# Macaron block in one kernel: inverse root moved to GpSimd, normalising shared with ScalarE, and a new order of work between the stages

**Profile.** The page is one execution under the profiler, slowest core; times in us unless marked ns, Lnnn a source line. Parts: engine busy times, 40 slices in busy tenths (PEclk is TensorE's granted clock), DMA queues, the critical chain, the costliest instruction groups (busy, mean ns, idle before and its releaser), DMA issues.

```text
span 564.0 us, 8517 instructions
## 1 busy us (share of the span) xinstructions
PE 524.9 (93%) x3052; PEld 395.9 (70%) x3052; DVE 440.1 (78%) x931; ACT 219.7 (39%) x339; POOL 104.4 (19%) x98
## 2 busy tenths in 40 slices
PE   5779999996879999999999999999999998999996
PEld 4569999995656565656566555656578777999995
DVE  7689989888676869777877879697654649898987
ACT  1544444442253443344344344443410434444442
POOL 5564335400040000000000000000060005343410
PEclk9899999999897999999999999999999989999999
DMA  8911111000000000000000000000030001112002
GB/s 265 414 41 38 56 37 37 1 2 1 1 0 2 0 1 0 1 2 1 1 0 1 1 1 1 0 2 1 0 122 29 1 0 39 37 56 57 0 0 77
DMA packets 9249, 18.68 MB, mean 33 GB/s; under 512 B 1280, under 2 KB 3328, under 8 KB 9088
## 3 DMA queue, kind: packets, MB, share of 16 engines
q1 hardware_dynamic: 8928, 18.22, 9.6%
q10 hardware_dynamic: 288, 0.02, 0.0%
HBM read 17.20 MB, written 1.05 MB: 32 GB/s over the span
## 4 chain that ended last, share of the span: by engine, by line
PE 85%; DVE 8%; ACT 4%; issue 2%; DMA 0%; POOL 0%; SPq 0%; DVEq 0%
PE ps L227 20%; PE ps L228 18%; PE ps L229 18%; PE ps L531 12%; PE ps L547 6%; PE ps L631 5%; PE ps L503 3%; DVE x L896 2%; PE ps L506 1%; DVE m_lo L902 1%; ACT pr L743 1%; PE ps L364 1%; PE ps L406 1%; DVE xT_lo L845 1%; DVE xn L838 1%
## 5 line engine op out<-in xcount | busy, mean ns | idle before, releaser
L743 ACT ACTIVATE pr<-ps 128x1024 f32<-128x1024 f32 (+1 forms) x96 | 78.1, 814 | 139.3 <-PE ps L229 138.6
L896 DVE SCALAR_TENSOR_TENSOR x<-ps,g_now,x 128x256 f32<-128x256 f32 x256 | 105.9, 474 | 16.6 <-PE ps L229 16.5
L300 POOL TENSOR_TENSOR w_hi<-w_raw,ones 128x512 fp32r<-128x512 f32 x36 | 38.6, 1072 | 377.0 <-DMA w_raw<-in_ffn 249.9
L227 PE MATMUL ps<-w_hi,m_hi 128*128 128x256 f32 x288 | 81.6, 283 | 7.0 <-DVE m_lo L902 7.0
L229 PE MATMUL ps<-w_hi,m_lo 128*128 128x256 f32 x288 | 81.5, 283 | 0.0
L228 PE MATMUL ps<-w_lo,m_hi 128*128 128x256 f32 x288 | 81.4, 283 | 0.0
L531 PE MATMUL ps<-pr,vv 128*64 128x512 f32 (+3 forms) x384 | 72.7, 499 | 7.1 <-ACT oT L749 7.1
L674 ACT CAST m_hi<-mm 128x512 fp32r<-128x512 f32 x72 | 44.8, 622 | 58.6 <-PE ps L229 58.4
L668 ACT ACTIVATE mm<-ps 128x512 f32<-128x512 f32 x72 | 43.1, 598 | 60.7 <-PE ps L229 56.7
L902 DVE TENSOR_TENSOR m_lo<-mm,m_hi 128x512 fp32r<-128x512 f32 x72 | 64.3, 895 | 0.9
L227 PEld LDWEIGHTS ps<-w_hi,m_hi 128*128 128x128 f32 x288 | 54.9, 191 | 11.4 <-DVE m_lo L902 6.3
(11 more groups left out here) (124 smaller groups left out, 914.7 us busy)
## 6 DMA issues: line engine op xcount, KB each, us to landing
w_raw<-in_ffn SPq DMA_DIRECT2D x36, 256.0 KB, 2.6
wo<-in_wo SPq DMA_DIRECT2D x1, 2048.0 KB, 12.9
x<-in_x SPq DMA_DIRECT2D x8, 128.0 KB, 2.7
out<-x SPq DMA_DIRECT2D x8, 128.0 KB, 1.9
uq<-in_uq SPq DMA_DIRECT2D x1, 512.0 KB, 6.0
uk<-in_uk SPq DMA_DIRECT2D x1, 512.0 KB, 6.8
qr<-in_qr SPq DMA_DIRECT2D x1, 512.0 KB, 7.6
qs<-in_qs SPq DMA_DIRECT2D x1, 512.0 KB, 8.2
```

The source lines that it names most:

```text
L227: nc.tensor.matmul(o, ah, bh, start=start, stop=False, skip_group_check=True)
L300: nc.gpsimd.tensor_tensor(w_hi[:, slot, :], w_raw[:, slot, :], ones[:, 0:1].to_broadcast([P, EW]), ALU.mult).then_inc(w_cut[f], 1)
L743: nc.scalar.activation(pr[:, g % NPB, :, 0:w], ps[g % 2][:, :, 0:w], ACT.Exp, scale=SCALE).then_inc(exp_done, 1)
L896: nc.vector.scalar_tensor_tensor(out=x[:, t, :], in0=unit_out(m, b), scalar=0.5 if j is None else g_now[:, t, j:j + 1], in1=x[:, t, :], op ...
```

**Old kernel.**

- median of 3 runs: 566.22 us (565.78 to 567.12)
- the profiled execution: 565.84 us, span 564.0 us
- mean granted TensorE clock: 0.985
- TensorE busy (PE): 524.9 us, 93%
- VectorE busy (DVE): 440.1 us, 78%
- ScalarE busy (ACT): 219.7 us, 39%
- GpSimd busy (POOL): 104.4 us, 19%
- chain that ended last, by engine: PE 85%, DVE 8%, ACT 4%, issue 2%

**Reference program.**

```python
# x: (1024 tokens, 256); e: 2 shared experts, 16 routed experts of width 128
def layernorm(x): return (x - mean(x)) / sqrt(var(x) + 1e-5)

def ffn(x):
    shared = sum_e gelu(x @ Wsh_up[e]) @ Wsh_down[e]
    probs = softmax(x @ W_router); gate = probs where in the top 2, else 0
    routed = sum_e (gelu(x @ Wrt_up[e]) * gate[:, e]) @ Wrt_down[e]
    return shared + routed

def attn(x):                      # 16 heads, 128 content + 64 rotary columns
    c_Q, c_KV = x @ W_DQ.T, x @ W_DKV.T          # 64 columns each
    q = [c_Q @ W_UQ.T, rope(c_Q @ W_QR.T)]; k = [c_KV @ W_UK.T, rope(x @ W_KR.T)]
    w = softmax(causal(clip(q @ k.T, -80, 80)) / sqrt(192))
    return (w @ (c_KV @ W_UV.T)) @ W_O.T

x = x + 0.5 * ffn(layernorm(x))
x = x + attn(layernorm(x))
x = x + 0.5 * ffn(layernorm(x))
```

**Change tried.** The inverse root becomes one power on GpSimd, with the negated mean and the product of the two made beside it. Odd tiles (and all four of the first half of the attention norm) are normalised by ScalarE as `Identity(x * rstd + shift)`, the others by VectorE. Transposes of a half go to two PSUM pairs, four banks, so none waits for the split of the tile two before it; other buffers are moved to fit. At the start the second half's norm stands before the first GELU, and the first shared expert's two halves come first there. At the join to attention the filler is gone, `make_b`, the projections, the first scores and the transposes of the values stand in another order and the values are made in two halves; tables of ScalarE are touched early by one-column operations. Before the second feed-forward its filler is gone and the first down product stands before the second half's transposes. The filler at the start is 12 and 3 products, was 16. The last routed block makes the attention norm's first statistics one unit earlier.

```diff
-FIRST = [(j, half) for half in range(2) for j in range(E_SH)]
+FIRST = ([(j, half) for j in range(E_SH) for half in range(2)], [(j, half) for half in range(2) for j in range(E_SH)])
...
-WARM = 16
+WARM = 12
...
+def on_scalar(l, t):
+
+    return t % 2 == 1 or (l == 1 and t < HT)
...
-        def tr_ps(t):
-            return ps[3][:, t % 2, 0:D]
+        def tr_ps(l, t):
+            pair = {(0, 0): (3, 0), (0, 1): (1, 3), (1, 0): (3, 0), (1, 1): (3, 1), (2, 0): (2, 3), (2, 1): (3, 1)}[l, t // HT]
+            return ps[pair[t % HT // 2]][:, t % 2, 0:D]
...
-        first_pair_ps = [(ps[3][:, 0, :], ps[3][:, 1, :]), (ps[0][:, 0, :], ps[3][:, 1, :]),
-                         (ps[1][:, 0, :], ps[1][:, 1, :]), (ps[2][:, 1, :], ps[1][:, 1, :])]
+        first_pair_ps = [(ps[0][:, 0, :], ps[0][:, 1, :]), (ps[2][:, 0, :], None),
+                         (ps[3][:, 1, :], ps[2][:, 0, :]), (ps[3][:, 0, :], None)]
...
+            def inverse_roots(l, half):
+
+                w = slice(half * HT, (half + 1) * HT)
+                pool.wait_ge(ln[l]["mean_ready"], half + 1)
+                nc.gpsimd.tensor_scalar(minus_mean[:, w], mv[:, w, 0], -1.0, None, ALU.mult)
+                pool.wait_ge(ln[l]["var_ready"], half + 1)
+                nc.gpsimd.tensor_tensor(rstd[:, w], rs_a[:, w], minus_half[:], ALU.pow).then_inc(ln[l]["rstd_ready"], 1)
+                pool.wait_ge(ln[l]["rstd_ready"], half + 1)
+                nc.gpsimd.tensor_tensor(shift[:, w], minus_mean[:, w], rstd[:, w], ALU.mult
+                                        ).then_inc(ln[l]["shift_ready"], 1)
+
+            pool.wait_ge(consts, 5)
+            inverse_roots(0, 0)
+            inverse_roots(0, 1)
...
             experts_loop(0)
+            inverse_roots(1, 0)
+            inverse_roots(1, 1)
+            pool.wait_ge(ln[1]["shift_ready"], 2)
...
             experts(1)
+            inverse_roots(2, 0)
+            inverse_roots(2, 1)
             experts_loop(1)
...
-                    pe.wait_ge(ln[l]["xn_ready"], t + 1)
-                    if t >= 2:
-                        pe.wait_ge(ln[l]["xlo_ready"], t - 1)
+                    pe.wait_ge(ln[l]["xn_by_scalar" if on_scalar(l, t) else "xn_by_vector"], normalised(l, t))
+                    if t >= HT and (l > 0 or t >= HT + 2):
+                        pe.wait_ge(ln[l]["xlo_ready"], 2 if l == 0 else HT)
+                    if l == 1 and t == 2:
+                        pe.wait_ge(fs[0]["x_done"], in_x(NU - 1))
+                    if l == 1 and t == HT + 2:
+                        pe.wait_ge(b_used, 1)
...
-                pe.wait_ge(ln[2 * f]["xlo_ready"], HT)
-                shared_up(0)
-                shared_up(1)
-                if f == 1:
-
-                    warm(WARM // 2, ps[0][:, 0, 0:P])
-                norm_T(2 * f, HT, NT)
-                pe.wait_ge(ln[2 * f]["xlo_ready"], NT)
-                pe.wait_ge(wr_split, 1)
-                logits_T(0)
-                logits_T(1)
-                shared_up(2)
-                down(0, 0, FIRST[0][0])
+                def shared_down(n):
+                    down(n, n % 2, FIRST[f][n][0])
+
+                if f == 0:
+                    pe.wait_ge(ln[0]["xlo_ready"], HT)
+                    shared_up(0)
+                    pe.wait_ge(ln[0]["xlo_ready"], NT)
+                    shared_up(1)
+                    pe.wait_ge(wr_split, 1)
+                    logits_T(0)
+                    logits_T(1)
+                    shared_up(2)
+                    shared_down(0)
+                else:
+                    pe.wait_ge(ln[2]["xlo_ready"], HT)
+                    shared_up(0)
+                    shared_up(1)
+                    shared_down(0)
+                    norm_T(2, HT, NT)
+                    shared_down(1)
+                    pe.wait_ge(ln[2]["xlo_ready"], NT)
+                    logits_T(0)
+                    logits_T(1)
+                    shared_up(2)
 
                 pe.wait_ge(s["lT_ready"], 2)
...
+                    if g == 0:
+                        pe.wait_ge(v_ready, 1)
+                        pe.wait_ge(qs_done, 2)
+                    if g == 2 * KB:
+                        pe.wait_ge(v_ready, 2)
...
+                norm_T(1, 0, HT)
+                pe.wait_ge(fs[0]["x_done"], in_x(NU))
                 make_b(0)
-                norm_T(1, 0, HT)
                 pe.wait_ge(kvq_split, 1)
                 project(0)
-                pe.wait_ge(fs[0]["x_done"], in_x(NU))
-                make_b(1)
-                pe.wait_ge(alo_ready, 2)
-                warm(WARM, ps[2][:, 1, 0:P])
                 norm_T(1, HT, NT)
 
-                pe.wait_ge(ln[1]["xlo_ready"], NT)
                 pe.wait_ge(qr_split, 3)
+                pe.wait_ge(kr_ready, 1)
                 pe.wait_ge(cq_ready, 1)
                 unit(0, 0, *first_pair_ps[0])
-                pe.wait_ge(kr_ready, 1)
                 unit(0, 1, *first_pair_ps[1])
                 project(1)
+                make_b(1)
                 pe.wait_ge(ql_done, 2)
                 pe.wait_ge(klo_ready, 1)
                 pe.wait_ge(fhi_ready, 2)
                 pe.wait_ge(flo_ready, 2)
                 scores(0)
+                pe.wait_ge(kr_ready, 2)
+                scores(1)
+                pe.wait_ge(b_used, 2)
+                turn_values(0)
                 pe.wait_ge(cq_ready, 2)
-                pe.wait_ge(kr_ready, 2)
                 unit(0, 2, *first_pair_ps[2])
+                pe.wait_ge(v_ready, 1)
                 unit(0, 3, *first_pair_ps[3])
...
+                        if p == 0 and j == 1:
+                            pe.wait_ge(qs_done, 3)
+                            turn_values(1)
...
             warm(WARM, ps[0][:, 0, 0:P])
             norm_T(0, 0, HT)
+            warm(WARM // 4, ps[2][:, 0, 0:P])
+            norm_T(0, HT, NT)
...
+                    if on_scalar(l, t):
+                        sc.wait_ge(ln[l]["shift_ready"], half + 1)
+                        if t >= HT:
+                            sc.wait_ge(ln[l]["xT_done"], t - HT + 1)
+                        nc.scalar.activation(xn[:, t % HT, :], x[:, t, :], ACT.Identity, bias=shift[:, t:t + 1],
+                                             scale=rstd[:, t:t + 1]).then_inc(ln[l]["xn_by_scalar"], 1)
...
             def attention():
+                normalise_tokens(1, 0)
...
+                norm_hi(1, 0)
                 take_b(0)
-                norm_hi(1, 0)
+                nc.scalar.activation(spare[:], ones[:, 0:1], ACT.Exp)
+                normalise_tokens(1, 1)
                 queries_high(0)
-                take_b(1)
                 norm_hi(1, 1)
                 keys_high(0)
                 high(0, 0)
                 high(0, 1)
                 queries_high(1)
+                take_b(1)
+                expo(0)
+                expo(1)
...
+            sc.wait_ge(consts, 5)
+            nc.scalar.activation(spare[:], ones[:, 0:1], ACT.Gelu)
+            for half in range(2):
+                normalise_tokens(0, half)
+                norm_hi(0, half)
...
-                var, r, a = mv[:, w, 1], rstd[:, w], rs_a[:, w]
-                step(nc.vector.tensor_scalar(a, var, EPS, None, ALU.add))
-                step(nc.vector.tensor_scalar(r.bitcast(I32), a.bitcast(I32), -0.5, float(RSQRT_MAGIC), ALU.mult,
-                                             ALU.add))
-                for _ in range(NEWTON):
-                    step(nc.vector.scalar_tensor_tensor(out=var, in0=r, scalar=-0.5, in1=r, op0=ALU.mult,
-                                                        op1=ALU.mult))
-                    step(nc.vector.tensor_tensor(var, var, a, ALU.mult))
-                    step(nc.vector.scalar_tensor_tensor(out=r, in0=var, scalar=1.5, in1=r, op0=ALU.add,
-                                                        op1=ALU.mult))
+                    ins = nc.vector.bn_aggr(mv[:, t, :], bst[:, t, :])
+                ins.then_inc(ln[l]["mean_ready"], 1)
+                ve.wait_ge(ln[l]["mean_ready"], tiles[0] // HT + 1)
+                nc.vector.tensor_scalar(rs_a[:, w], mv[:, w, 1], EPS, None, ALU.add).then_inc(ln[l]["var_ready"], 1)
...
+                if f == 0:
+                    low(0, 0)
+                    low(1, 1)
+                    router_1()
+                    low(2, 2)
+                    router_2()
+                    low(3, 3)
+                    accumulate(2, 2, 0)
+                    router_3()
+                else:
+                    low(0, 0)
+                    normalise_tokens(2, 1)
+                    low(1, 1)
+                    norm_low(2, HT, NT)
+                    accumulate(1, 1, 0)
+                    low(2, 2)
+                    router_1()
+                    low(3, 3)
+                    router_2()
+                    router_3()
+                low(4, 4)
+                accumulate(3, 3, 1)
...
-                        if last and m == 2 * RING - 2:
```

(108 more changed lines are left out.)

51 lines of the change are left out of this document (22 added, 29 removed).

**After the run.** Change in run time: -3.3%.

The changed kernel takes 547.39 us (median of 4, 546.60 to 549.24) against 566.67 us on the same chip: a ratio of 0.9669, 95% interval 0.9646 to 0.9691, that is 19.3 us less by the medians. The profiled execution, the slowest of the four, took 549.24 us, span 547.5 us, 16.5 us less than the profiled one of before; differences between the two traces add up to this smaller number.

A forecast was written before the change was run, and what follows sets the result against it. The prediction took TensorE, busy 93% of the span, as the bound. It summed 5 + 4.5 + 0.7 = 10.2 us of savings, so 566.2 becomes about 556 us, range 549 to 562.

The forecast's parts named there:

- 5 us at the start: At the start: faster inverse root, shared normalisations and the second half transposed before the first GELU is awaited give about 5 us.
- 4.5 us at the join to attention: Between first feed-forward and attention: filler, table load and two TensorE waits sum to 8.9 us, of which 4.5 us counted.
- 0.7 us before the second feed-forward: Before the second feed-forward: TensorE is not starved, removed filler gives perhaps 0.5 to 1 us, entered as 0.7.
- filler 3.77: Between first feed-forward and attention: 32 filler products take 3.77 us on the chain and go away.
- table load 1.28: At the join: a 1.28 us ACT operation without an operand stands before the first exponential and is moved earlier.
- waits 1.8 and 2.0: At the join: TensorE waits 1.8 us for the last sum and 2.0 us for the values' copy.
- The discount: At the join: 8.9 us cut to 4.5, as part turns into other waits for VectorE's and ScalarE's rotations and high and low parts.
- The rival named in the prediction: Three norms: slow GpSimd power delays each 3 us, less filler lowers the clock for 4 us; 569 us, slower 0.07.
- for which I had given about 3 us: At the start: GpSimd's power takes perhaps 1 us for about 2, and normalisations on ScalarE may return about 2 us.
- where I had given 2.5: At the start: second half transposed before the first GELU is awaited, about 2.5 us back of a 3.8 us gap.
- The feared side: GpSimd's slow power and its queue, which also cuts weights, delay norms and first weights; 569 us, chance of slower 0.07.

**Why the prediction had the side right and the size wrong.**

The forecast was 556 us (549 to 562) from a sum of 5 us at the start, 4.5 us at the join to attention and 0.7 us before the second feed-forward. The kernel took 547.39 us, 19.3 us less than 566.67 (ratio 0.9669).

**Main cause: the join from the first feed-forward to attention became 14.6 us shorter (42.7 to 28.1 us in the traces), because work of VectorE and ScalarE that stood in front of TensorE's operands went or was moved, and the filler products there went.** TensorE's idle time in it fell by 6.4 us, its filler of 3.8 us went, and the remaining products took 4.3 us less at a mean granted clock of 0.97 in place of 0.90. Undoing single parts in the changed kernel shows what carried it. With the attention norm's inverse root and all its tiles back on VectorE the kernel took 553.36 us (6.0 us more), with the second score step back behind the rotary units 552.31 us (4.9 us more), with the filler back 552.17 us (4.8 us more by the medians, 3.9 by the ratios). In their traces the join alone took 31.0, 32.7 and 31.1 us in place of 28.1, which is 2.9 + 4.6 + 3.0 = 10.5 of the 14.6 us; they were undone one at a time, so the sum is rough. The other 4 us were not taken apart. The early table load, the new place of the weight fold (`make_b`) and the four PSUM banks are candidates; the 2.7 us of waits for low parts of transposed tiles are absent from all three traces, which keep the four banks.

**The step that failed is the size of the join: "I count 4.5 us".** The terms that I read off the trace (filler 3.77, table load 1.28, waits 1.8 and 2.0) were 8.9 us, and I cut them in half because VectorE and ScalarE still had the rotations and splits to make. The join gave 14.6 us, of which 13.7 were left at the output projections. Three things were wrong.

- The discount had the wrong sign. The idle time that went (6.4 us) and the filler (3.8 us) alone are 10.2 us, more than the undiscounted sum. TensorE's waits showed only the links that ended last. Behind them VectorE was busy for 30.4 of 42.7 us, and the first half's inverse root stood in front of the last sums. The norm's part of this, about 5.5 us, was taken away, so that not only the named waits ended but the rotations behind them began earlier (first rotary unit 12.1 us earlier).
- The waits were not all counted. Besides the two named ones TensorE waited 2.7 us in the join for low parts of transposed tiles, and these waits are gone.
- No term stood for a higher clock. The products in the join ran at a mean granted clock of 0.90, with TensorE idle for 8.8 of 42.7 us, and at 0.97 with 2.4 us idle. The same products took 4.3 us less, of which by the mean clocks at most about 3.4 us are the clock (an estimate). The Trainium skill, "TensorE: Matmul & The Clock Gate", section "What's actually happening", says that the throttled level is the default and that activity releases it; the two windows, 0.90 with 8.8 us idle and 0.97 with 2.4 us idle, agree.

**The filler was mis-read as pure cost.** The prediction took 3.77 us for it because it lay on the chain. Left out of the kernel before and nothing else changed, the time was 567.05 us against 565.62 us, with a granted clock down to 0.968 in its slowest run (0.981 to 0.988 with it). The one traced run of that kernel, the fastest at 562.62 us and a clock of 0.983, did keep the gain, and where the slower ones lost it is open. Put back into the changed kernel the filler cost 3.0 us in the trace of the join and 3.9 to 4.8 us in the times, at a clock of 0.983 to 0.988. So the 3.8 us are there reliably only together with the other parts. The filler's price depends on the stalls around it, and the chain cannot show that. The rival named in the prediction, in which less filler lowers the clock and eats the gain, fits the kernel before, by its granted clocks, and not the changed one, where TensorE is idle for 2.4 us in the join.

**The start was right in its sum at that point, and wrong at the end of the stage.** I gave it 5 us. The router's second product did come 5.4 us earlier (28.2 to 22.8 us). Inside, the terms were off. The power on GpSimd and half of the normalisations on ScalarE, for which I had given about 3 us, and the second half's tiles, which now stand ahead of the first product, together brought that product 1.2 us forward (15.00 to 13.83 us). The second half's norm ahead of the first GELU brought the other 4.2 us, where I had given 2.5. I also read 4.95 us as the price of four normalisations. They take 1.39 us when GpSimd is idle, and were slow beside its weight cuts; in the changed kernel two of them are again (2.44 us for two). But by the first routed block 2.0 us were left and by the start of attention none (131.1 and 131.3 us). The prediction had no term for what takes place behind the start. Two things did:

- GpSimd's splits of the attention weights wait for a load and run at the same time in both kernels (from 24.1 and 23.9 us). The router's chain, 5.4 us earlier, now meets more of them: a small operation with two SBUF operands took up to 1.42 or 2.07 us in place of 0.29. Such excess adds up to about 4.0 us before and 7.5 us after. With those splits moved to GpSimd's idle time at 104 us, the router's operations took 0.29 us each but one (0.82 us), the first routed block began at 36.7 us in place of 42.0, and the kernel took 542.53 us, 4.9 us less (4.1 by the ratios). The Trainium skill, "SBUF — State Buffer", section "Who interferes with whom", says that a VectorE instruction with two SBUF inputs contends with a GpSimd instruction that reads SBUF and that `tensor_reduce` never does on trn2; the reduction in the same stretch took 0.29 us both times, so the trace agrees.
- The attention norm's first statistics stand one unit earlier and delay a low part; TensorE waits 2.3 us. With them back at the old place attention began 2.1 us earlier and the kernel took 546.31 us. So this part of the change did not help.

**The second feed-forward gave 3.0 us, not 0.7.** The output projections take 28.4 us in both, and the stretch from the last of them to the last small router product went from 15.9 to 12.7 us. Half of this is the clock of one trace. The kernel before without its join filler has the same code there and took 14.3 us at a granted clock of 1.00, against 15.9 us at 0.89. The kernel before, the same without its join filler, and the changed kernel:

```profile
443.80:459.70 15.90, 14.18 (x80) 0.89 0.00 0
439.80:454.10 14.30, 12.59 (x80) 1.00 0.01 1
430.30:443.00 12.70, 12.02 (x76) 1.00 0.01 2
```

The other 1.6 us are the change's own, in place of 0.7; no run took them apart. The removed filler, the down product placed ahead of the transposes and the shared normalising are candidates.

**The feared side did not come.** A power of 128 x 4 numbers on GpSimd takes 1.04 to 1.13 us, with 0.2 us each for the negation and the product around it. At the last routed block it is 1.4 us from the variance to the shift, against 2.0 us of Newton steps: little shorter in itself, and VectorE is free meanwhile. GpSimd's first weight cut at the start did begin 1.6 us later (7.94 to 9.54 us), but TensorE never waited for weights there: its waits before the first product are for normalised tiles.

**What to carry to other kernels.**

In a stretch where TensorE is fed by other engines, sum the busy time of the feeding engine, not only the named waits: taking work off it moves all that stands behind, and the products then also run at the higher clock level, which was by estimate at most 3.4 of 14.6 us here. Filler products should be judged together with the stalls around them: leaving the same filler out gained nothing by the median in one kernel, and putting it back cost 3 to 5 us in the other. A gain won early must be followed to the end of its stage; here it moved the router's chain into GpSimd's work, and shifting GpSimd's work into idle time brought it back. When a stretch differs between two traces, compare its clock in a third run with the same code before giving the difference to the change.

**What the runs showed of the hardware that was not expected.**

- A VectorE operation of 128 x 128 with two SBUF operands grew from 0.29 us to as much as 2.07 us beside GpSimd's splits, a low part of 128 x 512 from 0.69 to 1.71 us (2.85 us in the kernel before); the same tiles' reductions stayed at 0.29 us.
- A normalisation of 128 x 256 on VectorE (one SBUF tile, two columns of factors) took 0.35 us with GpSimd idle and 1.2 us beside GpSimd's weight cuts.
- In the kernel before without its filler, ten runs spread over 6.3 us (562.62 to 568.93) with the granted clock from 0.983 to 0.968, while the kernel before spread over 2.1 us in the 13 runs beside it (and over 3.8 us in 8 runs on another chip, at 0.979 to 0.991).
